# Scores for the row maxima of heads 0 and 1 computed between the last Q and K products, and one subtraction moved in GpSimd's order

## The chip, the cores and the metric

The kernel runs on one core of a Trainium2 chip. The number is the device time of one execution in microseconds. The engines work side by side and wait for each other through semaphores: TensorE (PE, matmuls into the eight PSUM banks), VectorE (DVE), ScalarE (ACT), GpSimd (POOL) and SyncE (SP), which issues most of the DMAs. ScalarE issues some DMAs too.

## The reference, cut to what matters

```python
# x: (2, 1024, 1024), H = 32 heads of HD = 32
xn = _layernorm(x, axis=-1)

# attention on xn
q = (xn @ wq).reshape(b, s, H, HD); k = (xn @ wk).reshape(b, s, H, HD); v = (xn @ wv).reshape(b, s, H, HD)
q = _apply_rotary(q, cos, sin); k = _apply_rotary(k, cos, sin)
scores = jnp.einsum('bqhd,bkhd->bhqk', q, k) * scale
scores = jnp.where(causal[None, None], scores, jnp.finfo(scores.dtype).min)
out = jnp.einsum('bhqk,bkhd->bqhd', jax.nn.softmax(scores, axis=-1), v).reshape(b, s, d) @ wo

# feed-forward on xn: 4-bit weights, (low/high nibble - zero) * scale by groups of 64
w = _dequantize(W_q, scale, zero)
ffn = jnp.einsum('bsi,oi->bso', xn, w)
return x + out + ffn
```

## The kernel before

Every float32 operand of a large product is kept as two float16 parts, high and low, and a product is three matmuls: high by high, high by low and low by high. The program has three stages, each with one function per engine; each engine runs its own function from top to bottom, so the order written in it is the order of its work.

**Stage 1** (`norm_*`) normalises and transposes x into `xnT_h`/`xnT_l` and multiplies V for the first batch entry. It is untouched.

**Stage 2** (`qk_*`) makes Q and K in 32 units n = 0 to 31 (four groups of eight heads; in each group four units of Q, then four of K). A unit is 48 matmuls of 512 columns (lines 982 to 984) into two banks, of four (`banks[2k]`, `banks[2k+1]`, k = n % 2). VectorE multiplies the unit by cosine and sine (`rotate`, lines 881 to 884), GpSimd subtracts and adds these products (lines 812 and 813), ScalarE takes the high half of the result (line 848), VectorE the low half (`rotated_low`, line 861; it runs for unit n-1 in VectorE's round n), and ScalarE sends both to DRAM with four DMAs (`chunk_out`, line 828). Beside this the kernel splits the output and feed-forward weights in 16 jobs: ScalarE the high half (line 836), VectorE the low half (`job_low`, line 936), one job in each of the rounds n = 15 to 30, with SyncE loading and storing it. A job's high half stands on ScalarE behind the four DMAs of its round. SyncE loads heads 0 to 2 of Q and K (lines 690 to 693) after job 11. VectorE copies the identity matrix to float32 (`ident32`, line 964) in round 26, and GpSimd writes the masks and constants (`constants`, lines 786 to 798) ahead of its round 26.

**Stage 3** (`attn_*`) runs over 64 pairs of batch entry and head. For head n TensorE first computes the scores with queries on the partitions, in 12 *segments* of 128 to 512 columns (line 1368), only so that VectorE can take the row maxima (lines 1253 and 1256, `row_maxima` at 1270). The maxima are transposed (`transpose_max`, 1419), copied as a high and a low half (`copy_rows`, ScalarE, 1143; `rows_low`, VectorE, 1276) and put into two extra rows of Q by SyncE (`max_rows`, 991). Then TensorE computes the scores with keys on the partitions, nine *units* u = 0 to 8 (line 1383), ScalarE takes the exponentials (`exps`, 1187), ScalarE and VectorE make their high half (1194, and `high`, the cast of 1152 columns at line 1281), GpSimd the low half in three pieces c = 0, 1, 2 (`low`, two instructions of 768 columns each, line 1100), and TensorE multiplies by V (`pv`, 1411 and 1412). Segments run two heads ahead, and `pv` one head behind.

VectorE's cast for head n stands in its round n+1, behind the first segment maximum of that round; GpSimd's piece c = 2 of head n waits for it (`s_hid`). PSUM allows three banks for segments, so segment s+3 waits for the maximum of segment s. The rest of TensorE's time is filled by *pieces* (24 matmuls, lines 220 to 222) of V for the second batch entry, of the feed-forward product and of the output product; piece p of V is taken from PSUM by ScalarE (`v_high`, 1170) and VectorE (`evacuate`, 1296), and stored by SyncE (`store_piece`, 1011).

After every fourth head a group of four head outputs is split: `group_high` on ScalarE (1153), and `group_low` on GpSimd (1116, 1024 columns), which stands behind pieces 0 and 1 of heads n = 6, 10, ..., 62; TensorE transposes both halves in the next two heads (1426).

Between stage 2 and stage 3's loop, heads 0 and 1 have no earlier head to hide in: their 24 segments stand alone with pieces 0 and 1 of V between them (lines 1433 to 1440), and VectorE does their maxima there (lines 1309 to 1321).

Of the kernel before, what the change touches and what calls it, by code (L numbers as in the profile page):

```python
# [95 lines left out]
def build(nc, x, wq, wk, wv, wo, w_packed, w_scale, w_zero, cos_t, sin_t, out):  # L96
# [10 lines left out]
    with ExitStack() as whole:  # L107
# [91 lines left out]
        def piece(pe, p, acc, chunks):  # L199
# [374 lines left out]
        MAX_AT, SCALE_AT, FIRST_JOB, CONST_AT = 12, 13, 14, 26  # L574
# [107 lines left out]

        def load_qk(sp, n):
# [21 lines left out]
        def qk_sync(sp):  # L705
# [62 lines left out]
            for j in range(JOBS):  # L768
# [5 lines left out]
                if j == 11:  # L774
# [40 lines left out]
        def qk_act(act):  # L815
# [8 lines left out]
            def chunk_out(n, part, ab, src):  # L824
                g, w, tc = n // CH, (n % CH) // TC, n % TC
                scr = q_scr if w == 0 else k_scr
                dst = scr[tc // 2, g * HG:(g + 1) * HG, part, 16 * ab:16 * ab + 16, 512 * (tc % 2):512 * (tc % 2) + 512]
                act.dma_start(dst.rearrange("h i s -> h i s"), src).then_inc(s_st[n % 2], 16)

# [8 lines left out]
            for n in range(NGRP * CH):  # L838
                g, m, k = n // CH, n % CH, n % 2
                if m == 0:  # L840
                    split(g, 1)
                elif m == TC and g + 1 < NGRP:
                    split(g + 1, 0)
                for ab in range(2):
# [4 lines left out]
                wait(act, s_rl, 2 * (n + 1))  # L849
                wait(act, s_rh, 2 * (n + 1))  # L850
                for part, src in ((0, rh), (1, rl)):
                    for ab in range(2):
                        chunk_out(n, part, ab, src[:, k, ab])
                if FIRST_JOB <= n < FIRST_JOB + JOBS:
                    job_high(n - FIRST_JOB)

# [6 lines left out]
        def qk_dve(dve):  # L863
# [78 lines left out]
            for n in range(NGRP * CH):  # L942
# [3 lines left out]
                rotate(n)  # L946
                if n >= 1:
                    rotated_low(dve, n - 1)
                if m == 0 and n > 0:
# [11 lines left out]
                if FIRST_JOB < n <= FIRST_JOB + JOBS:  # L961
                    job_low(n - FIRST_JOB - 1)
                if n == CONST_AT:
                    nc.vector.tensor_copy(ident32, ident[:]).then_inc(s_i32, 1)

        def qk_pe(pe):
# [3 lines left out]
            for n in range(NGRP * CH):  # L970
# [5 lines left out]
                wait(pe, s_pr, n - 1)  # L976
                for ab in range(2):
# [7 lines left out]
                ins.then_inc(s_ps, 1)  # L985

        def attn_sync(sp):
# [48 lines left out]
            max_rows(0)  # L1036
            store_piece(0)
# [55 lines left out]
        def attn_pool(pool):  # L1093
# [29 lines left out]
            for n in range(PAIRS):  # L1123
                if n >= 1:
                    low(n - 1, 2)
                if n >= 2:
# [3 lines left out]
                if high_group(n) is not None:  # L1130
                    group_low(high_group(n))
# [5 lines left out]
        def attn_act(act):  # L1137
            def copy_rows(n):
                wait(act, s_mt, n + 1)
                if n >= 2:  # L1140

                    wait(act, s_mrow[(n - 2) % 4], 32 * ((n - 2) // 4 + 1))
# [420 lines left out]
```

## Time and profile before

| | |
|---|---|
| median of 3 runs | 1337.47 us (1337.22 to 1338.83) |
| profiled execution: time, span | 1337.42 us, 1335.5 us |
| PE busy | 1280.8 us (96%) |
| DVE busy | 1009.3 us (76%) |
| POOL busy | 803.8 us (60%) |
| ACT busy | 782.4 us (59%) |
| mean granted TensorE clock | 0.997 |
| chain that ended last | PE 69%, DVE 14%, ACT 8%, issue 5%, POOL 2%, DMA 1% |

The span runs from the first to the last instruction; 1.9 us of the execution's time lie outside it. Busy shares are averages over the three stages. The chain is the work that ended last, followed back step by step to what released it.

### The profile page before, as it was taken

How to read it: one execution, taken by the hardware profiler on the slowest of the kernel's cores; microseconds unless marked ns; L12 is line 12 of the kernel's file. 1: busy time of each engine (PE TensorE's matmuls, PEld its weight loads, DVE VectorE, ACT ScalarE, POOL GpSimd, SP SyncE). 2: the span in 40 equal slices, each digit the busy share in tenths (PEclk: the TensorE clock that was granted, in tenths of full speed). 3: DMA queues.
4: the chain of work that ended last, by engine and by line, in shares of the span. 5: the costliest groups of instructions: out<-in, count | busy, mean ns of one | idle time of the engine just before them, and what ended most of it. 6: DMA issues, size and time to landing. Idle time of an engine off the chain costs nothing.

```text
span 1335.5 us, 29141 instructions
## 1 busy us (share of the span) xinstructions
PE 1280.8 (96%) x10944; PEld 707.0 (53%) x10944; DVE 1009.3 (76%) x2270; ACT 782.4 (59%) x1327; POOL 803.8 (60%) x552
## 2 busy tenths in 40 slices
PE   3999999999999979999999999999999999999998
PEld 1454444444444435656655665566565665566543
DVE  7896488876665688888888888888888888888221
ACT  4646011112212238888888878788888888887610
POOL 0000224223234228889989889888988998988700
PEclk9999999999999989999999999999999999999999
DMA  7555956525455545557753332442463353331141
GB/s 293 208 171 118 249 172 207 172 78 167 164 166 166 171 69 74 72 109 103 96 159 105 112 97 89 125 150 88 134 206 89 120 166 91 94 91 53 59 148 55
DMA packets 149131, 175.45 MB, mean 131 GB/s; under 512 B 46080, under 2 KB 103424, under 8 KB 148992
## 3 DMA queue, kind: packets, MB, share of 16 engines
q1 hardware_dynamic: 131584, 156.81, 42.6%
q10 hardware_dynamic: 17408, 16.78, 3.9%
q8 instruction: 88, 1.44, 0.5%
q14 instruction: 51, 0.42, 0.1%
HBM read 113.38 MB, written 59.90 MB: 130 GB/s over the span
## 4 chain that ended last, share of the span: by engine, by line
PE 69%; DVE 14%; ACT 8%; issue 5%; POOL 2%; DMA 1%; ACTq 0%; SPq 0%; POOLq 0%; DVEq 0%
PE bank L220 8%; PE bank L221 8%; PE bank L222 8%; PE bank L1368 7%; PE bank L1383 7%; PE bank L982 6%; PE bank L984 6%; PE bank L983 6%; PE bank L1411 5%; PE bank L1412 5%; DVE arena L1256 2%; ACT arena L1187 2%; POOL arena L1100 2%; ACT arena L1194 1%; DVE arena L1281 1%
## 5 line engine op out<-in xcount | busy, mean ns | idle before, releaser
L1100 POOL TENSOR_TENSOR arena<-arena 128x768 f16<-128x768 f32 x384 | 620.6, 1642 | 104.5 <-DVE arena L1281 81.2
L1187 ACT ACTIVATE arena<-bank 128x512 f32<-128x512 f32 x448 | 263.2, 588 | 75.6 <-PE bank L1383 75.1
L1253 DVE CUSTOM_DVE_ANT_0 bank<-bank,arena 128x128 f32<-128x128 f32 (+3 forms) x512 | 242.7, 500 | 83.6 <-PE bank L1368 83.4
L1194 ACT ACTIVATE arena<-arena 128x768 f16<-128x768 f32 (+1 forms) x320 | 248.4, 776 | 6.1
L220 PE MATMUL bank<-wslot,xnT_h 128*128 128x512 f16 x640 | 243.9, 381 | 3.1 <-DVE arena L1296 1.6
L222 PE MATMUL bank<-wslot,xnT_l 128*128 128x512 f16 x640 | 242.9, 380 | 0.0
L221 PE MATMUL bank<-wslot,xnT_h 128*128 128x512 f16 x640 | 242.6, 379 | 0.0
L1368 PE MATMUL bank<-arena 96*128 96x512 f16 (+3 forms) x768 | 220.6, 327 | 13.7 <-DVE arena L1256 13.7
L1383 PE MATMUL bank<-arena 98*128 98x128 f16 (+3 forms) x1152 | 220.6, 272 | 2.6 <-ACT arena L1187 1.1
L812 POOL TENSOR_TENSOR arena<-arena 128x512 f32<-128x512 f32 x32 | 54.5, 1702 | 239.6 <-DVE arena L884 239.4
L982 PE MATMUL bank<-xnT_h,arena 128*128 128x512 f16 x512 | 194.1, 379 | 2.5 <-DVE arena L884 2.5
L983 PE MATMUL bank<-xnT_l,arena 128*128 128x512 f16 x512 | 194.0, 379 | 0.0
L984 PE MATMUL bank<-xnT_h,arena 128*128 128x512 f16 x512 | 194.0, 379 | 0.0
L1256 DVE TENSOR_REDUCE arena<-bank 128x1 f32<-128x512 f32 x256 | 169.2, 683 | 17.9 <-PE bank L1368 17.9
L1411 PEld LDWEIGHTS bank<-arena 128*128 128x128 f16 x2304 | 160.3, 96 | 30.3
L1412 PE MATMUL bank<-arena 128*128 128x65 f16 x2304 | 176.1, 192 | 0.0
L1411 PE MATMUL bank<-arena 128*128 128x65 f16 x2304 | 175.8, 194 | 0.0
L1412 PEld LDWEIGHTS bank<-arena 128*128 128x128 f16 x2304 | 151.4, 98 | 30.2
L1383 PEld LDWEIGHTS bank<-arena 98*128 98x128 f16 x1152 | 91.6, 97 | 66.0 <-ACT arena L1187 17.3
L848 ACT ACTIVATE arena<-arena 128x512 f16<-128x512 f32 x64 | 36.8, 618 | 126.5 <-issue 74.4
L1187 ACT ACTIVATE arena<-arena 128x512 f32<-128x512 f32 x128 | 79.6, 622 | 51.1 <-DVE arena L1262 51.0
L222 PEld LDWEIGHTS bank<-wslot,xnT_l 128*128 128x128 f16 x640 | 61.6, 96 | 77.6 <-issue 1.3
(114 smaller groups left out, 1724.9 us busy)
## 6 DMA issues: line engine op xcount, KB each, us to landing
arena<-v_scr SPq DMA_DIRECT2D x64, 130.0 KB, 2.4
arena<-in_L_attn_x SPq DMA_DIRECT2D x16, 512.0 KB, 7.8
q_scr<-arena ACTq DMA_DIRECT2D x64, 128.0 KB
k_scr<-arena ACTq DMA_DIRECT2D x64, 128.0 KB
w_scr<-arena SPq DMA_DIRECT2D x32, 256.0 KB, 2.2
arena<-q_scr SPq DMA_DIRECT2D x64, 128.0 KB, 2.5
arena<-k_scr SPq DMA_DIRECT2D x64, 128.0 KB, 2.5
wslot<-w_scr SPq DMA_DIRECT2D x16, 512.0 KB, 4.2
```

Source lines behind the costliest of these rows:

```text
L220: pe.matmul(acc[:], xnT_h[:, c, at], w_h, start=(c == 0), stop=False)
L221: pe.matmul(acc[:], xnT_h[:, c, at], w_l, start=False, stop=False)
L222: ins = pe.matmul(acc[:], xnT_l[:, c, at], w_h, start=False, stop=(c == IC - 1))
L982: pe.matmul(acc[:], qk_wh[:, w, c, ab], hi, start=(c == 0), stop=False)
L983: pe.matmul(acc[:], qk_wh[:, w, c, ab], lo, start=False, stop=False)
L984: ins = pe.matmul(acc[:], qk_wl[:, w, c, ab], hi, start=False, stop=(c == IC - 1))
L1100: nc.gpsimd.tensor_tensor(p_l[:, n % 2, cs], p32[:, cs], p_h[:, n % 2, cs], ALU.subtract).then_inc(s_lop, 1)
L1187: act.activation(p32[:, 512 * u:512 * u + 512], src, ACT.Exp, scale=scale).then_inc(s_exp, 1)
L1368: pe.matmul(acc[:, 0:w], q_st[0:KR, k, t * P:(t + 1) * P], k_st[0:KR, k, k0:k0 + w], start=True, stop=True).then_inc(s_a, 1)
L1383: ins = pe.matmul(acc[:, col:col + tiles * P], k_st[0:KR + 2, k, kt * P:(kt + 1) * P], q_st[0:KR + 2, k, t * P:(t + tiles) * P], start=Tru ...
L1411: pe.matmul(acc, p_h[:, n % 2, at:at + P], v, start=(kt == 0), stop=False)
L1412: ins = pe.matmul(acc, p_l[:, n % 2, at:at + P], v, start=False, stop=(kt == t))
```

## The change

**Segments earlier.** The helpers for segments and maxima move out of stage 3 so that both stages can call them. The 24 segments of heads 0 and 1 stand between the matmuls of units 27 to 31, one after every third of a unit's 16 steps of three matmuls, five in each of units 27 to 30 and four in unit 31. Their banks are 7, 4 and 6 in turn (0 to 3 are in use by the units). VectorE does the maxima of unit n+1's segments in its round n: two behind `rotate`, two behind `rotated_low`, the fifth behind `job_low`. Head 0's row maxima are transposed within unit 30, ScalarE's `copy_rows(0)` stands at the end of its round 29, and VectorE's `rows_low(0)` in round 30.

**What has to be ready earlier.** SyncE loads heads 0 to 2 after job 9 instead of 11; `ident32` and `constants` move from round 26 to 25; ahead of unit 27 TensorE waits for `ident32`.

**The last unit's way out.** ScalarE does `v_high(0)` ahead of the high half of unit 31, and the four DMAs of unit 31 are issued by SyncE, behind `max_rows(0)`. VectorE starts stage 3 with the low half of unit 31 and the evacuations of pieces 0 and 1. Pieces 0 and 1 stand together on TensorE, in banks 4 and 6. ScalarE's waits for the stores of Q, K and the jobs move to head 2.

**GpSimd.** `group_low(g)` stands behind piece 2 of the head, in the next round, instead of behind pieces 0 and 1.

```diff
@@ piece
-                    if p < FIRST_T:
+                    if p < 2:
+                        wait(pe, s_max, 2 * NSEG - 1 + p)
+                    elif p < FIRST_T:
                         wait(pe, s_fe, p)
...
-        MAX_AT, SCALE_AT, FIRST_JOB, CONST_AT = 12, 13, 14, 26
+        MAX_AT, SCALE_AT, FIRST_JOB, CONST_AT = 12, 13, 14, 25
+        FIRST_PRE, PRE_SEGMENTS = 27, 5
...
+        def segment_bank(cnt):
+            return (banks[7], banks[4], banks[6])[cnt % 3] if cnt < 2 * NSEG else a_bank[cnt % 3]
+        def piece_bank(p):
+            return turn[0] if p == 0 else f_bank[0]
+        def pre_segments(n):
+            first = PRE_SEGMENTS * (n - FIRST_PRE)
+            return range(max(first, 0), min(max(first + PRE_SEGMENTS, 0), 2 * NSEG))
+        def segment(pe, n, s):
+            t, k0, w, diagonal = SEGMENTS[s]
+            k, cnt = n % 4, NSEG * n + s
+            if s == 0:
+                wait(pe, s_ld[k], 64 * (n // 4 + 1))
+            wait(pe, s_max, cnt - 2)
+            pe.matmul(segment_bank(cnt)[:, 0:w], ...
...
@@ qk_sync
-                if j == 11:
+                if j == 9:
                     wait(sp, s_qwl, 2 * NGRP)
                     for n in range(3):
                         load_qk(sp, n)
...
@@ qk_act
+                if n == NGRP * CH - 1:
+                    v_high(act, 0)
                 for ab in range(2):
                     wait(act, s_rot, 2 * n + ab + 1)
...
-                wait(act, s_rl, 2 * (n + 1))
-                wait(act, s_rh, 2 * (n + 1))
-                for part, src in ((0, rh), (1, rl)):
...
+                if n < NGRP * CH - 1:
+                    wait(act, s_rl, 2 * (n + 1))
+                    wait(act, s_rh, 2 * (n + 1))
+                    for part, src in ((0, rh), (1, rl)):
+                        for ab in range(2):
+                            chunk_out(act, n, part, ab, src[:, k, ab])
                 if FIRST_JOB <= n < FIRST_JOB + JOBS:
                     job_high(n - FIRST_JOB)
+                if n == NGRP * CH - 3:
+                    act.wait_ge(s_const, 7)
+                    copy_rows(act, 0)
...
@@ qk_dve
                 rotate(n)
+                pre = pre_segments(n + 1)
+                if n + 1 == FIRST_PRE:
+                    dve.wait_ge(s_const, 7)
+                if n == NGRP * CH - 1:
+                    row_maxima(dve, 1)
...
+                maxima(0, 2)
                 if n >= 1:
                     rotated_low(dve, n - 1)
+                maxima(2, 4)
+                if n == NGRP * CH - 2:
+                    rows_low(dve, 0)
...
                     job_low(n - FIRST_JOB - 1)
+                maxima(4, PRE_SEGMENTS)
                 if n == CONST_AT:
                     nc.vector.tensor_copy(ident32, ident[:]).then_inc(s_i32, 1)
...
@@ qk_pe
+                pre = list(pre_segments(n))
+                if n == FIRST_PRE:
+                    pe.wait_ge(s_vl0, 16)
+                    pe.wait_ge(s_i32, 1)
...
-                ins.then_inc(s_ps, 1)
+                        if ab == 1 and c == IC - 1:
+                            ins.then_inc(s_ps, 1)
+                        if (IC * ab + c) % 3 == 2 and pre:
+                            cnt = pre.pop(0)
+                            segment(pe, cnt // NSEG, cnt % NSEG)
+                        if n == NGRP * CH - 2 and ab == 0 and c == 3:
+                            transpose_max(pe, 0)
...
@@ attn_sync
             max_rows(0)
+            n = NGRP * CH - 1
+            wait(sp, s_rh, 2 * (n + 1))
+            wait(sp, s_rl, 2 * (n + 1))
+            for part, src in ((0, rh), (1, rl)):
+                for ab in range(2):
+                    chunk_out(sp, n, part, ab, src[:, n % 2, ab])
             store_piece(0)
...
@@ attn_pool
                 if n >= 1:
                     low(n - 1, 2)
+                    if high_group(n - 1) is not None:
+                        group_low(high_group(n - 1))
...
                 low(n, 0)
                 low(n, 1)
-                if high_group(n) is not None:
-                    group_low(high_group(n))
...
@@ attn_dve
-            dve.wait_ge(s_const, 7)
-            for s in range(NSEG):
-                seg_max(0, s)
...
+            rotated_low(dve, NGRP * CH - 1)
+            evacuate(0)
...
@@ attn_pe
-            for n in range(2):
-                filler = piece(pe, n, f_bank[0], range(IC))
-                for s in range(NSEG):
-                    segment(n, s)
...
+            for p in range(2):
+                fill(piece(pe, p, piece_bank(p), range(IC)), IC)
+            pe.wait_ge(s_const, 7)
```

The instructions of the changed program carry its own line numbers: 1081 to 1083 are a unit's matmuls, 706 a segment, 957 to 960 `rotate`, 937 `rotated_low`, 1012 `job_low`, 723 and 726 segment maxima, 1058 the identity's copy, 757 the DMAs of Q and K, 1212 GpSimd's `low`, 1221 its `normalise`, 1228 `group_low`.

TensorE at the start of unit 27, after the change:

```order
L1083 MATMUL bank<-xnT_h,arena 128x512
L1081 MATMUL bank<-xnT_h,arena 128x512 [waits ident32_ready,v_batch0_low_ready,rotation_products_ready]
L1082 MATMUL bank<-xnT_l,arena 128x512
L1083 MATMUL bank<-xnT_h,arena 128x512
L1081 MATMUL bank<-xnT_h,arena 128x512
L1082 MATMUL bank<-xnT_l,arena 128x512
L1083 MATMUL bank<-xnT_h,arena 128x512
L1081 MATMUL bank<-xnT_h,arena 128x512
L1082 MATMUL bank<-xnT_l,arena 128x512
L1083 MATMUL bank<-xnT_h,arena 128x512
L706 MATMUL bank<-arena 128x512 [waits qk_loaded0]
```

The wait for `ident32` stood ahead of the first segment, behind unit 31; it now stands ahead of the whole of unit 27, four units earlier.

VectorE in round 26, before:

```order
L881 TENSOR_TENSOR arena<-bank,arena 128x512 [waits rotated_ready,qk_product_ready]
L882 TENSOR_TENSOR arena<-bank,arena 128x512
L883 TENSOR_TENSOR arena<-bank,arena 128x512
L884 TENSOR_TENSOR arena<-bank,arena 128x512
L861 TENSOR_TENSOR arena<-arena 128x512 [waits rotated_high_ready] x2
L936 SCALAR_TENSOR_TENSOR arena<-arena,w_up 128x1024 [waits split_high_ready]
L964 CAST arena<-ident 128x128
```

and after:

```order
L1058 CAST arena<-ident 128x128
L957 TENSOR_TENSOR arena<-bank,arena 128x512 [waits rotated_ready,qk_product_ready]
L958 TENSOR_TENSOR arena<-bank,arena 128x512
L959 TENSOR_TENSOR arena<-bank,arena 128x512
L960 TENSOR_TENSOR arena<-bank,arena 128x512
L726 TENSOR_REDUCE arena<-bank 128x1 [waits score_segment_ready,constants_ready]
L726 TENSOR_REDUCE arena<-bank 128x1 [waits score_segment_ready]
L937 TENSOR_TENSOR arena<-arena 128x512 [waits rotated_high_ready] x2
L726 TENSOR_REDUCE arena<-bank 128x1 [waits score_segment_ready] x2
L1012 SCALAR_TENSOR_TENSOR arena<-arena,w_up 128x1024 [waits split_high_ready]
L723 ISA bank,arena<-bank,arena 128x128 [waits score_segment_ready]
L723 ISA arena 128x1
```

Two maxima now stand between `rotate` and `rotated_low`, two behind it, and one behind the job's low half; the copy of the identity stands at the end of round 25.

GpSimd around heads 6 and 7, before:

```order
L1100 TENSOR_TENSOR arena<-arena 128x768 [waits probs_high_act_ready] x4
L1116 TENSOR_TENSOR arena<-arena 128x1024 [waits o_high_ready]
L1100 TENSOR_TENSOR arena<-arena 128x768 [waits probs_high_dve_ready,probs_high_act_ready]
L1100 TENSOR_TENSOR arena<-arena 128x768 [waits probs_high_act_ready]
L1109 TENSOR_TENSOR arena<-arena 128x8x32 [waits head_parts_summed]
L1100 TENSOR_TENSOR arena<-arena 128x768 [waits probs_high_act_ready] x4
```

and after:

```order
L1212 TENSOR_TENSOR arena<-arena 128x768 [waits probs_high_act_ready] x4
L1212 TENSOR_TENSOR arena<-arena 128x768 [waits probs_high_dve_ready,probs_high_act_ready]
L1212 TENSOR_TENSOR arena<-arena 128x768 [waits probs_high_act_ready]
L1228 TENSOR_TENSOR arena<-arena 128x1024 [waits o_high_ready]
L1221 TENSOR_TENSOR arena<-arena 128x8x32 [waits head_parts_summed]
L1212 TENSOR_TENSOR arena<-arena 128x768 [waits probs_high_act_ready] x4
```

`group_low`, the row with 1024 columns, has moved past the two instructions of piece 2, whose first waits for VectorE's cast (`probs_high_dve_ready`), and now stands ahead of the next head's pieces 0 and 1.

## Rows read from the trace of the kernel before

**Rows 1.** Windows of 20 us: stretch, length, busy (x instructions), PEclk, DMA share, GB/s.
```profile
460.00:480.00 20.00, 15.16 (x66) 6.50 (x64) 14.76 (x31) 3.34 (x5) 5.59 (x4) 0.91 0.32 102
480.00:500.00 20.00, 17.84 (x88) 8.03 (x87) 15.00 (x44) 9.50 (x16) 4.68 (x3) 0.91 0.45 55
```

**Rows 2.** TensorE in order of time: start, duration, line [idle before <-releaser].
```profile
413.89 0.38 PE L982 MATMUL bank<-xnT_h,arena 128*128 128x512 f16 x1
...
465.47 0.38 PE L984 MATMUL bank<-xnT_h,arena 128*128 128x512 f16 x1
...
471.59 0.39 PE L1368 MATMUL bank<-arena 96*128 96x512 f16 x1 [3.79 <-DVE arena L1256]
...
490.16 0.38 PE L1383 MATMUL bank<-arena 98*128 98x512 f16 x1
```

**Rows 3.** VectorE in order of time, rounds 25 to 27 and round 31.
```profile
410.81 1.28 DVE L861 TENSOR_TENSOR arena<-arena 128x512 f16<-128x512 f32 x2
...
415.92 1.28 DVE L936 SCALAR_TENSOR_TENSOR arena<-arena,w_up 128x1024 f16<-128x1024 f32 x1 [3.83 <-ACT arena L836]
...
419.51 2.35 DVE L861 TENSOR_TENSOR arena<-arena 128x512 f16<-128x512 f32 x2
...
426.89 0.22 DVE L964 CAST arena<-ident 128x128 f32<-128x128 f16 x1
...
466.19 0.68 DVE L881 TENSOR_TENSOR arena<-bank,arena 128x512 f32<-128x512 f32 x1
```

**Rows 4.** GpSimd in order of time, the last of the constants.
```profile
416.02 3.51 POOL L797 MEMSET arena<- 2x4096 f16 x1
```

**Rows 5.** The page's costliest groups: a maximum over 512 columns: busy, mean ns | idle before.
```profile
L1256 DVE TENSOR_REDUCE arena<-bank 128x1 f32<-128x512 f32 x256 | 169.2, 683 | 17.9 <-PE bank L1368 17.9
```

**Rows 6.** ScalarE in order of time, from stage 2 to heads 0 and 1.
```profile
470.96 2.44 ACTq L828 DMA_DIRECT2D k_scr<-arena  x4
...
490.44 0.61 ACT L1170 ACTIVATE arena<-bank 128x512 f16<-128x512 f32 x1 [9.63 <-PE bank L222]
...
492.36 1.08 ACT L1187 ACTIVATE arena<-bank 128x512 f32<-128x512 f32 x2
...
501.98 1.09 ACT L1187 ACTIVATE arena<-bank 128x512 f32<-128x512 f32 x2
```

**Rows 7.** SyncE's DMA issues in order of time.
```profile
480.83 3.36 SPq L991 DMA_DIRECT2D arena<-arena  x2
...
484.77 2.10 SPq L690 DMA_DIRECT2D arena<-q_scr  x1
...
495.86 1.38 SPq L991 DMA_DIRECT2D arena<-arena  x2
```

**Rows 8.** DMA issues by line: count, KB each, median us to landing.
```profile
v_scr<-arena SPq DMA_DIRECT2D x16, 260.0 KB, 8.6
```

**Rows 9.** The cast at line 1281, all of them: duration ns min/median/max.
```profile
L1281 DVE CAST arena<-arena x64: 748/750/2366, 503.4 to 1257.6; 128x1152 f16<-128x1152 f32 x64
```

**Rows 10.** VectorE in order of time, the casts of heads 33 to 36.
```profile
897.69 0.75 DVE L1281 CAST arena<-arena 128x1152 f16<-128x1152 f32 x1
...
909.17 2.35 DVE L1281 CAST arena<-arena 128x1152 f16<-128x1152 f32 x1
...
922.10 0.75 DVE L1281 CAST arena<-arena 128x1152 f16<-128x1152 f32 x1
...
934.35 0.75 DVE L1281 CAST arena<-arena 128x1152 f16<-128x1152 f32 x1
```

**Rows 11.** GpSimd in order of time, from head 34's group_low.
```profile
908.79 2.12 POOL L1116 TENSOR_TENSOR arena<-arena 128x1024 f16<-128x1024 f32 x1
...
911.67 3.24 POOL L1100 TENSOR_TENSOR arena<-arena 128x768 f16<-128x768 f32 x2 [0.76 <-DVE arena L1281]
...
915.44 6.45 POOL L1100 TENSOR_TENSOR arena<-arena 128x768 f16<-128x768 f32 x4
```

**Rows 12.** TensorE in order of time, head 35.
```profile
912.18 0.23 PE L1368 MATMUL bank<-arena 96*128 96x128 f16 x1 [0.49 <-DVE arena L1256]
```

More of the change, by code:

```diff
@@ L681, in y_slot @@
             return (p - FIRST_F) % 3, (p - FIRST_F) // 3, p % 2, (p - FIRST_F) // 2
+        def segment_bank(cnt):
[11 more added lines that the diff above has]
+            wait(pe, s_max, cnt - 2)
+            pe.matmul(segment_bank(cnt)[:, 0:w], q_st[0:KR, k, t * P:(t + 1) * P], k_st[0:KR, k, k0:k0 + w],
+                      start=True, stop=True).then_inc(s_a, 1)
@@ new lines, in transpose_max, with seg_max @@
+        def transpose_max(pe, n):
+            wait(pe, s_mr, n + 1)
+            wait(pe, s_c[1], n - 2)
+            pe.transpose(turn[1][0:QT, 0:P], row_max, ident32).then_inc(s_mt, 1)
+        def seg_max(dve, n, s):
+            t, k0, w, diagonal = SEGMENTS[s]
+            cnt = NSEG * n + s
+            wait(dve, s_a, cnt + 1)
+            if s == 0:
+                wait(dve, s_mr, n - 1)
+            src, dst = segment_bank(cnt)[:, 0:w], mx[:, n % 2, k0 // 512, t:t + 1]
+            if diagonal:
+                nc.vector.tensor_tensor_reduce(src, src, later_keys[:, 512 - w:512], 1.0, -3.0e38,
+                                               ALU.add, ALU.max, dst).then_inc(s_max, 1)
+            else:
+                nc.vector.tensor_reduce(dst, src, AX.X, ALU.max).then_inc(s_max, 1)
@@ L1355, in attn_pe @@
         def attn_pe(pe):
-            pe.wait_ge(s_const, 7)
-            pe.wait_ge(s_i32, 1)
-            pe.wait_ge(s_pr, NGRP * CH - 1)
-            def segment(n, s):
-                t, k0, w, diagonal = SEGMENTS[s]
-                k, cnt = n % 4, NSEG * n + s
-                acc = a_bank[cnt % 3]
-                if s == 0:
-                    wait(pe, s_ld[k], 64 * (n // 4 + 1))
-                wait(pe, s_max, cnt - 2)
-                pe.matmul(acc[:, 0:w], q_st[0:KR, k, t * P:(t + 1) * P], k_st[0:KR, k, k0:k0 + w],
-                          start=True, stop=True).then_inc(s_a, 1)
             def unit(n, u):
@@ L1413, in pv @@
                 ins.then_inc(s_pv, 1)
-            def transpose_max(n):
-                wait(pe, s_mr, n + 1)
-                wait(pe, s_c[1], n - 2)
-                pe.transpose(turn[1][0:QT, 0:P], row_max, ident32).then_inc(s_mt, 1)
             def transpose_group(g, part, bank, free):
```

108 lines of the change are left out of this document (42 added, 66 removed).

## The prediction

> **What bounds the kernel.** I read the page's shares first: TensorE is busy for 96% of the span and holds 69% of the chain. So only TensorE's idle or slow time can be won, and the change must be read where that lies. The windows show two places. The first is the passage from the last Q and K unit into the head loop [rows 1]: in 40 us TensorE is idle for 4.84 + 2.16 = 7.0 us, and the granted clock is 0.91, that is, about 3.6 us in each window at 1.2 instead of 2.4 GHz, which loses 1.8 us twice. What this costs in all is read from the order in time: the last unit's last matmul starts at 465.47, the first head's first unit at 490.16 [rows 2]. Between them stand 48 matmuls of V and 24 segments with 9,216 columns. A matmul of 512 columns takes 0.216 us here (51.8 us for the 240 from 413.89 to the end of the one at 465.47), so 24 segments take 3.9 us and the pieces 10.4: 14.3 of 24.5 us are work, some 10.2 are idle or slow.
>
> The second place is in the loop. VectorE's cast takes 0.75 us as a rule, and up to 2.37 [rows 9]. It is long where GpSimd's `group_low` is running: `group_low` holds from 908.79 to 910.91, the cast starts at 909.17 and ends at 911.52 [rows 10, 11]. VectorE's next maximum is late with it, and TensorE's fifth segment waits, visibly for 0.49 us [rows 12]. Heads measured from cast to cast take 11.48 us (909.17 - 897.69) without a group, 12.93 in the head that follows a long cast, and 12.25 in the next [rows 10]. Both of the latter transpose half a group and differ in nothing but the long cast: it costs 12.93 - 12.25 = 0.68 us. I count it 14 times, for heads 6, 10, ..., 58; head 62's cast is only slightly longer than the rule and no segments are left behind it.
>
> **Part 1: GpSimd's order.** `group_low` leaves the place ahead of the cast, so the cast of head n = 4k+2 starts free and takes 0.75. Gain: 14 x 0.68 = 9.5 us. What is late next? From that cast's start, GpSimd needs 0.9 until piece 2 starts (the cast and a signal), 3.24 for it, 2.1 for `group_low`, 0.57 for the normalisation (915.44 - 911.67 - 3.20) and 6.45 for pieces 0 and 1 [rows 11]: 13.25 us. The next cast is due after 12.25. So it is the new cast that meets GpSimd, by 1.0 us, and as the old one ended 0.6 after GpSimd did, the new one ends 13.87 after the start instead of 13.0: late by 0.87, where the old one was late by 1.6 and cost 0.68. If the cost only begins behind a slack (1.6 - 0.68 = 0.92), the new lateness is just inside it and costs nothing; if the cost is in proportion, 0.68 x 0.87 / 1.6 = 0.37 comes back, and 0.31 x 14 = 4.3 us are left. The segment that waits can only be held by a maximum that is needed at a fixed time, so I hold the slack for the truer picture and take 0.6 x 14 = **8.4 us**; bounds 4.3 and 9.5. GpSimd recovers: its round takes 0.9 + 3.24 + 0.57 + 6.45 = 11.16 against heads of 11.48. `group_low`'s result is needed two heads later.
>
> **Part 2: the passage.** The idle time is to be filled, but three things become late in its place.
>
> TensorE waits for `ident32` ahead of unit 27, which starts at 413.89 [rows 2]. In the old order VectorE ends job 10's low half at 417.1 (415.92 and 1.2 until the next) and the copy costs 0.15 more (the row at 426.89) [rows 3], so the wait ends at 417.3: a new stall of **3.4 us** in a stretch where there was none. After the old stall of 3.79 us [rows 2] the clock fell to the lower level for a while, worth up to 1.8; so 3.4 to 5.2. The five units then take 51.8 and the segments 3.9: stage 2 ends at 473.0 to 474.8, the V pieces 10.4 later, at 483.4 to 485.2, against 490.16.
>
> Whether the copy itself is later depends on round 25's low halves, which now lie beside the constants' long memset of 3.51 us [rows 4]: 1.28 as in the old round 25 [rows 3], up to 3.5 more if GpSimd shut VectorE out. The job's low half at 415.92 ran beside that memset at its usual 1.28, so I take none. The Trainium skill, page "SBUF — State Buffer", section "Who interferes with whom", says that a VectorE instruction with two SBUF inputs collides only with a GpSimd instruction that reads SBUF, which a memset does not; by this the copy is not late either, and the rows agree.
>
> VectorE is the second bound. Its round was: `rotate` 2.4, low halves 2.35 (slowed by GpSimd's rotation beside them, 1.28 when free), 3.83 until ScalarE's DMAs and high half are done, the job's low half 1.2: 9.8 us. Two maxima (683 ns each, 0.6 from start to start) [rows 5] now lie ahead of the low halves, and one behind the job; the two in the middle lie in the 3.83 of waiting. That gives 9.8 + 1.8 = 11.6 us, or 10.5 if the low halves are free, against TensorE's 10.36 + 0.78 = 11.1. Both are near: the first round waits for its second segment (about 12.9 after the stall), four more at 11.5, the row maxima and the extra copy 0.4. So the last `rotate` starts at 417.3 + 12.9 + 46 + 0.4 = 476.6 (474 to 479) against 466.19 [rows 3]. From there: 2.4, row maxima 0.15, low halves 2.35, the four DMAs of unit 30 2.54, piece 0's high half 0.55, two high halves 1.1, piece 1's high half and the table 1.92 (492.36 - 490.44) [rows 6]: 11.0 us. The first exponential starts at **487.6** (485.4, which is as soon as TensorE allows, to 490) against 492.36: a gain of 4.8 us.
>
> Third, what stands behind it. VectorE's evacuation of piece 1 follows the low half of unit 31 and comes some 0.6 us later after the first exponential than before: -0.6. SyncE has unit 31's four DMAs (2.5) and behind them the store of piece 0, head 3's loads (2.10 for the first [rows 7], some 4 in all), head 2's V, and only then `max_rows(1)`. Before, that one was issued 3.5 us after the first exponential and ended 4.9 after it (495.86 + 1.38) [rows 7]; now it is issued at some 6 to 7.6 and ends 1.4 later, while head 1 begins 9.6 after the first exponential (501.98 - 492.36) [rows 6]. Piece 0's store lands 8.6 after its issue [rows 8], that is about 10 after the exponential, and ScalarE's copy of piece 2 wants it at 9.1. Both push head 1 by 0 to 3.5 us: I take 1.8, once, since they overlap. GpSimd's start waits for unit 31's stores too, but it has slack in head 0. Sum of the passage: 4.8 - 0.6 - 1.8 = **2.4 us** (bounds: -1, with the rounds at their longest and the whole 3.5, and +6.3, with TensorE as the only bound).
>
> The last heads (60 to 63) and the output pieces run without segments; TensorE shows no wait that either part would touch, so nothing is counted.
>
> **Sum.** 1337.42 (the profiled execution, 0.05 under the median) - 8.4 - 2.4 = **1326.6 us**.
>
> **Rivals.**
> A. The passage closes fully: no clock loss, VectorE's low halves free, no push of head 1. For it: GpSimd's rotation is half over when they start. Against: two bounds within 0.5 us of each other rarely both stay quiet. It gives 1337.4 - 6.3 - 9.5 = 1321.6, one execution with the loop at its best.
> B. The cast meets GpSimd again in the next head, at a price in proportion. For it: GpSimd's 13.25 against 12.25. Against: the slack argued above. With it 4.3 for the loop and -1 to +2.4 for the passage: 1337.4 - 4.3 - 1 = about 1332.
> C. Slower. The long casts multiply: with the cast of head 4k+3 late, GpSimd starts behind and meets the cast of head 4k+4 as well, whose margin is 0.3 us (11.48 - 11.16). If each of the two costs the old 0.68, a group loses 0.68 more than before: + 9.5, less 2.4 for the passage: 1344.5. It decides from where the new cast is late by as much as the old (1.6, that is, if GpSimd's round were 0.8 longer than read). Nothing in the rows shows such a round.
> D. No change that can be told: B's loop with the passage at its worst and the price in the loop a little higher, some 2 us in all: 1335.5.
>
> **Chances.** The forecast 0.58, A 0.15, B 0.15, D 0.07, C 0.05. A measurement of this kernel tells 0.2%, 2.7 us, from no change; so faster 0.88, same 0.07, slower 0.05. The range is the forecast's own with A and B: 1320.5 to 1333.5.
>
> **What would show it.** In the changed profile: the casts of heads 6, 10, ..., 58 at 0.75 us, and those of heads 7, 11, ... at about 1.6; the head behind the first at 12.25, the one behind the second at 12.25 (forecast) or 12.6 (B); TensorE idle for about 3.4 us ahead of unit 27, released by VectorE's copy of the identity; the first exponential near 487.6, and head 1 begun 10.5 to 12 us behind it. I am wrong if unit 27 starts without a wait, if the last `rotate` starts before 474 or behind 479, or if the cast of a head 4k+3 costs as much as that of a head 4k+2 did.

## The result, and the profile after

The changed kernel takes 1329.29 us (median, 1327.21 to 1331.03) against 1337.47 us: ratio 0.9933, 95% interval 0.9918 to 0.9949. Timed again on two other chips it gave 0.9906 (0.9890 to 0.9922) and 0.9909 (0.9892 to 0.9925). The forecast was 1326.6 us, a ratio of 0.9919. So it is faster by 8 to 13 us, in the range. Whether the time came from where the forecast said is read from the trace.

The page of the kernel after: span, busy time and share of each engine, and the chain that ended last by engine.

```profile
span 1326.7 us, 29140 instructions
...
PE 1278.7 (96%) x10944; PEld 706.7 (53%) x10944; DVE 997.7 (75%) x2270; ACT 782.9 (59%) x1327; POOL 800.4 (60%) x552
...
PE 62%; DVE 19%; ACT 8%; issue 5%; ACTq 3%; DMA 1%; SPq 1%; POOL 0%; POOLq 0%; DVEq 0%
```

TensorE still bounds. The windows of the passage, with the columns of [rows 1]:

```profile
460.00:480.00 20.00, 20.00 (x96) 9.18 (x95) 14.50 (x30) 4.53 (x7) 3.17 (x4) 1.00 0.32 105
480.00:500.00 20.00, 15.72 (x84) 7.20 (x81) 12.21 (x31) 12.62 (x21) 9.09 (x6) 1.00 0.66 105
500.00:520.00 20.00, 19.92 (x180) 11.46 (x181) 15.71 (x43) 15.23 (x27) 15.21 (x11) 0.92 0.62 71
```

The first window was 15.16 us busy at a clock of 0.91 [rows 1] and is now full at 1.00. The second is idle for longer than before, 4.28 us, and a new stretch at a lower clock, 0.92, comes behind it. TensorE's two large waits (start, duration, line, [idle before, released by]):

```profile
417.96 0.59 PE L1081 MATMUL bank<-xnT_h,arena 128*128 128x512 f16 x1 [3.67 <-DVE arena L1058]
...
500.08 0.61 PE L1431 MATMUL bank<-arena 98*128 98x512 f16 x1 [3.37 <-DMA arena<-arena]
```

The second, in head 1 for the row of its maxima, is most of the idle time of the second window. The first is the forecast wait for the identity at unit 27, ahead of these windows. The clock fell behind it too; the windows around it, columns as above:

```profile
400.00:420.00 20.00, 16.33 (x72) 6.99 (x70) 11.19 (x18) 6.61 (x8) 8.70 (x10) 0.95 0.60 173
420.00:440.00 20.00, 20.00 (x93) 9.06 (x92) 11.45 (x23) 2.19 (x3) 4.98 (x4) 0.96 0.45 145
```

The nine matmuls from 417.96 to 421.59 take 3.63 us, where nine at 0.216 take 1.94: 1.7 us more, and 5.4 us with the wait. VectorE and ScalarE in order of time, which answer to [rows 3, 6] (L1058 is the identity's copy, L957 the rotation, L757 the stores of unit 30, L750 a high half, L1286 the exponentials):

```profile
417.60 0.22 DVE L1058 CAST arena<-ident 128x128 f32<-128x128 f16 x1
...
477.42 0.67 DVE L957 TENSOR_TENSOR arena<-bank,arena 128x512 f32<-128x512 f32 x1
...
481.20 2.44 ACTq L757 DMA_DIRECT2D k_scr<-arena  x4
...
486.20 0.61 ACT L750 ACTIVATE arena<-bank 128x512 f16<-128x512 f32 x1 [0.89 <-PE bank L225]
486.83 1.28 ACT L1286 ACT_TABLE_LOAD   x1
488.12 1.09 ACT L1286 ACTIVATE arena<-bank 128x512 f32<-128x512 f32 x2
```

SyncE's queue from unit 31's stores to head 1's row, which answers to [rows 7] (L766 the first of head 3's loads, L1096 the row of head 1's maxima):

```profile
486.20 2.46 SPq L757 DMA_DIRECT2D k_scr<-arena  x4
488.71 0.48 SPq L1116 DMA_DIRECT2D v_scr<-arena  x1
489.29 2.70 SPq L766 DMA_DIRECT2D arena<-q_scr  x1
...
494.36 1.43 SPq L1096 DMA_DIRECT2D arena<-arena  x2
```

The row is issued 6.2 us after the first exponential, where it was 3.5.

In the loop, all casts, then VectorE's casts of heads 34 to 36, then GpSimd from head 34's last piece on (L1228 is `group_low`), which answer to [rows 9 to 11]:

```profile
L1355 DVE CAST arena<-arena x64: 748/750/1962, 501.8 to 1248.4; 128x1152 f16<-128x1152 f32 x64
```
```profile
904.63 0.75 DVE L1355 CAST arena<-arena 128x1152 f16<-128x1152 f32 x1
...
916.87 1.60 DVE L1355 CAST arena<-arena 128x1152 f16<-128x1152 f32 x1
...
929.13 0.75 DVE L1355 CAST arena<-arena 128x1152 f16<-128x1152 f32 x1
```
```profile
905.52 3.25 POOL L1212 TENSOR_TENSOR arena<-arena 128x768 f16<-128x768 f32 x2 [1.24 <-DVE arena L1355]
908.73 2.13 POOL L1228 TENSOR_TENSOR arena<-arena 128x1024 f16<-128x1024 f32 x1
910.82 0.62 POOL L1221 TENSOR_TENSOR arena<-arena 128x256 f32<-128x256 f32 x1
911.39 6.47 POOL L1212 TENSOR_TENSOR arena<-arena 128x768 f16<-128x768 f32 x4
918.62 3.25 POOL L1212 TENSOR_TENSOR arena<-arena 128x768 f16<-128x768 f32 x2 [0.76 <-DVE arena L1355]
```

Head 34's cast is short, head 35's is the stretched one: it ends at 918.47, 0.61 after GpSimd's piece (911.39 + 6.47 = 917.86). Cast to cast is now 12.24 and 12.26 us, where the first of the two was 12.93.

The account of the two profiled executions, from cast 4 and cast 60 (549.19 and 1223.17 before; 548.83 and 1213.93 after): up to cast 4 0.36 us won (0.80 of it in the passage as it is measured below, and 0.44 lost ahead of it), from 4 to 60 673.98 - 665.10 = 8.88 won, behind cast 60 0.44 lost. That is 8.8 us, the difference of the spans.

### The profile page after: what moved, and what is told of

Read it like the earlier page. It is cut to its first block, busy times and chain, and to the rows that moved or that the text cites. A ratio compares the mean times of both kernels' runs of the same rounds, so it can differ in the third digit from the quotient of the medians.

```text
span 1326.7 us, 29140 instructions
## 1 busy us (share of the span) xinstructions
PE 1278.7 (96%) x10944; PEld 706.7 (53%) x10944; DVE 997.7 (75%) x2270; ACT 782.9 (59%) x1327; POOL 800.4 (60%) x552
## 4 chain that ended last, share of the span: by engine, by line
PE 62%; DVE 19%; ACT 8%; issue 5%; ACTq 3%; DMA 1%; SPq 1%; POOL 0%; POOLq 0%; DVEq 0%
PE bank L223 8%; PE bank L224 8%; PE bank L225 8%; PE bank L1431 8%; PE bank L706 7%; PE bank L1459 5%; PE bank L1460 5%; PE bank L1081 4%; PE bank L1082 4%; PE bank L1083 4%; DVE arena L937 3%; ACTq L757 3%; DVE arena L726 2%; ACT arena L1286 2%; DVE arena L1355 1%
## 5 line engine op out<-in xcount | busy, mean ns | idle before, releaser
L1286 ACT ACTIVATE arena<-bank 128x512 f32<-128x512 f32 x448 | 263.3, 588 | 78.9 <-PE bank L1431 78.5
L1286 ACT ACTIVATE arena<-arena 128x512 f32<-128x512 f32 x128 | 79.6, 622 | 41.7 <-DVE arena L1348 41.7
```

Source lines behind the costliest of these rows:

```text
L1286: act.activation(p32[:, 512 * u:512 * u + 512], src, ACT.Exp, scale=scale).then_inc(s_exp, 1)
```

## The experiments

Each stands with its ratio to the kernel before, which ran beside it. Two stretches separate the causes better than the whole time: the **loop**, from cast 4 to cast 60, and the **passage**. The passage is read from the start of rotation 25 (408.41 before, 408.85 after; where it starts differs by up to 2.6 us between executions of whatever kernel), first to ScalarE's table load and then on to cast 4.

| kernel | ratio (95%) | rotation to table | table to cast 4 | loop |
|---|---|---|---|---|
| before | 1 | 82.65 | 58.13 | 673.98 |
| after | 0.9933 (0.9918 to 0.9949) | 77.98 | 62.00 | 665.10 |
| loop_only | 0.9933 (0.9918 to 0.9949) | 82.87 | 58.14 | 665.10 |
| passage_only | 0.9982 (0.9971 to 0.9992) | 77.84 | 58.78 | 674.27 |
| rows_first | 0.9904 (0.9888 to 0.9919) | 77.97 | 59.40 | 665.07 |
| ident_early | 0.9890 (0.9872 to 0.9909) | 74.32 | 59.57 | 665.08 |
| after_again | 0.9906 (0.9890 to 0.9922) | 77.96 | 58.49 | 665.07 |
| both_moves | 0.9897 (0.9882 to 0.9912) | 74.30 | 59.58 | 665.10 |
| both_moves_cast_behind | 0.9896 (0.9880 to 0.9913) | 74.31 | 59.26 | 665.05 |
| group_twice | 1.0089 (1.0074 to 1.0104) | 78.95 | 58.82 | 683.83 |
| after_third | 0.9909 (0.9892 to 0.9925) | 77.94 | 58.42 | 665.10 |
| ident_again | 0.9908 (0.9892 to 0.9925) | 74.31 | 59.73 | 665.06 |
| group_small | 0.9885 (0.9869 to 0.9902) | 77.91 | 58.33 | 664.47 |
| cast_behind_old | 0.9998 (0.9987 to 1.0009) | 83.05 | 58.73 | 674.26 |

**The two parts apart.** loop_only is the kernel before with GpSimd's new order; passage_only is the changed kernel with the old one:

```
                 low(n - 1, 2)
+                if high_group(n - 1) is not None:
+                    group_low(high_group(n - 1))
...
-                if high_group(n) is not None:
-                    group_low(high_group(n))
```

> The kernel before, with group_low behind piece 2 and nothing else. Theory (the whole gain is the loop's): heads 5 to 60 take 0.67 us less per group of four, as in the changed kernel's trace (8.9 us between the casts of heads 4 and 60), so about 1328.6 to 1329 us; the casts of heads 6, 10, ... fall to 0.75 us and those of 7, 11, ... rise to 1.6. Rival (the two parts help each other, the passage has a real gain of its own): only 5 to 6 us of the gain are here, 1331.5 to 1332.5.

> The changed kernel with group_low back in its old place. Theory: the passage gains 4.2 us up to the first exponential and gives back 3.0 us at head 1, where TensorE waits for the maxima rows, and 1 to 1.3 us in a lower clock behind that wait; so 1336.5 to 1337.5, no change that can be told. Rival (the passage gains what the prediction had): 1335.

Measured: 1329.93 and 1335.85 us beside 1338.34 for the kernel before. The loop's whole gain is in loop_only, to the hundredth the same 665.10, and nothing of it in passage_only. The two are consistent with a plain sum: the loop's 8.9 us and the passage's 2.4 (1.1 to 3.9, by its ratio) make 11.3, and the changed kernel gained 9.0, 12.6 and 12.2 by its three ratios. In passage_only head 1 waits 1.32 us for its row and the clock stays at 1.00, so the 3.0 us and the lower clock that I expected there, from the first profile, did not come.

**Head 1's row.** In rows_first SyncE issues the row of head 1's maxima ahead of head 3's loads (`max_rows(1)` moved up, in head 0):

```
+                if n == 0:
+                    max_rows(1)
...
-                if n + 1 < PAIRS:
+                if 1 <= n and n + 1 < PAIRS:
```

> The changed kernel, with SyncE issuing the maxima rows of head 1 ahead of head 3's loads and head 2's V. Theory (the order on SyncE holds head 1): the issue moves from 494.4 to about 492.0, the wait of 3.4 us ahead of head 1 falls to 1 us or less and the clock does not drop, 3.3 to 4.3 us faster than the changed kernel: 1325 to 1326. Rival (the rows land late because the DMA queues are full of unit 31's stores and the store of piece 0, whatever their place): 1 us or less.

The row went out at 491.36 and head 1 did not wait for it. Another wait came in the place, for head 3's load of K, which now stands behind the row; TensorE, rows_first:

```profile
498.26 0.39 PE L706 MATMUL bank<-arena 96*128 96x512 f16 x1 [1.45 <-DMA arena<-k_scr]
```

From table to cast 4 it takes 59.40 us, more than the 58.4 to 58.5 of the changed kernel's two later executions. So the order of the queue moves the wait and removes nothing; its ratio is that of after_again and after_third. That 1325.91 us lies where the theory had put it is luck: the changed kernel itself took 1325.88 us when it was run again.

**The wait at unit 27.** ident_early issues the identity's copy on VectorE at the end of round 20 instead of 25.

```
-                if n == CONST_AT:
+                if n == 20:
```

> The changed kernel, with the identity's copy at the end of VectorE's round 20 instead of 25. TensorE's wait of 3.7 us ahead of unit 27 goes. Theory (once it waits no more, VectorE's and ScalarE's rounds set the end of the passage, and the first round alone gets shorter): the first exponential comes 1.5 to 2.5 us earlier, 1327 us. Rival (TensorE sets it): 3.7 us plus the lost clock, 5 us earlier, 1324. Second rival (head 1's wait for the rows hides it): no change.

The wait of 3.67 us is gone, and with it the lower clock (1.00 in both windows from 400 to 440 us). The last rotation starts 65.9 us after rotation 25 and not 68.6, and the table is loaded 3.7 us earlier, more than the 1.5 to 2.5 of the theory. What TensorE then waits for is the bank that VectorE's evacuation gives back. TensorE, then VectorE, both of ident_early (L937 the low halves, L1370 the evacuation):

```profile
485.40 0.39 PE L223 MATMUL bank<-wslot,xnT_h 128*128 128x512 f16 x1 [3.35 <-DVE arena L1370]
```
```profile
482.84 1.29 DVE L937 TENSOR_TENSOR arena<-arena 128x512 f16<-128x512 f32 x2 [3.66 <-ACT arena L920]
484.05 1.28 DVE L1370 SCALAR_TENSOR_TENSOR arena<-bank,arena 128x512 f16<-128x512 f32 x2
```

The evacuation stands behind the last unit's low halves, and these behind ScalarE's stores and high half. The wait at this place is 3.35 us where it was 0.64 in the changed kernel, 2.7 more. Table to cast 4 grew by only 1.1 us against after_again, since part of the wait lies ahead of the table's load (TensorE stands idle from 482.05, the load starts at 483.85): some 2.5 us are left in the profile. Since 1322.65 us was a larger gain than the profile could explain, I ran it again beside the changed kernel.

> The changed kernel as it is, beside the next one on one chip. It gave 0.9933 and 0.9906 of the kernel before on two chips; here again 0.990 to 0.994.

> The changed kernel with the copy of the identity at the end of round 20 in place of 25, a second time. Theory (the wait of 3.7 us at unit 27 goes and comes back only in part): 2 to 4 us under the changed kernel. Rival (the difference of 6.7 us seen the first time was between chips and executions, not the edit, since in the second call the changed kernel came within 1.5 us of the kernel with both moves): the same within 1 us.

1325.88 and 1326.72 us: no difference that the times can tell, so the second expectation's rival holds for the 6.7 us. Some 2.4 us show in all four executions with the early copy (133.6 to 134.0 us from rotation 25 to cast 4, against 136.2 to 136.6 for passage_only, after_again, after_third and group_small), but an interval of 2.2 us to either side doesn't show them in the time. The two profiled executions say where they went: ident_again wins 2.3 us in the passage over after_third, reaches rotation 25 1.4 us later, and loses 1.7 behind cast 60, where its clock fell (see *The end*).

> The changed kernel as it is, beside the next three on one chip. It should give 0.993 to 0.994 of the kernel before, that is 1329 us, and the stretch from cast 4 to cast 60 should again be 665.1 us.

> The changed kernel with two moves together: the row of head 1's maxima goes out ahead of the loads of head 3 on SyncE, and the copy of the identity runs at the end of round 20 of projection units rather than 25. Theory (the passage is one chain in which each wait hides part of the next): with the identity early, head 1's wait was only 0.47 us, so the early row adds at most 0.5 to 1 us to it, and the kernel is 1322 us (1320 to 1324), 6 to 8 us under the changed kernel. Rival (two waits that stand apart): the gains of the two runs add, 6.7 and 3.4 us, which gives 1319 us. Rival (the early row takes the place of head 3's loads and their wait comes instead, as in the run with the row alone, where TensorE waited 1.45 us for k_scr): no better than the identity alone or worse, 1322.7 to 1324 us.

1325.88 and 1324.41 us: the gains of 6.7 and 3.4 us that the expectation had taken from the first runs do not add. Both moves together are 1.5 us better than the changed kernel in the median, inside the uncertainty, and table to cast 4 is 59.58 us for ident_early's 59.57, so the early row adds nothing to the early copy. No version was shown to beat the changed kernel.

The same executions correct a reading of the first profile. Head 1's wait in after_third, and the row's issue there:

```profile
498.25 0.39 PE L1431 MATMUL bank<-arena 98*128 98x512 f16 x1 [1.36 <-DMA arena<-arena]
```
```profile
494.54 1.43 SPq L1096 DMA_DIRECT2D arena<-arena  x2
```

The issue ends at 495.97 and head 1 starts 2.3 us later; in the first profile it ended at 495.79 and head 1 started 4.3 us later. The wait of 3.37 us and the clock of 0.92 behind it (1.00 in after_third's same window) belong to that execution: in the five others with the copy and the row in their places (passage_only, after_again, after_third, group_twice, group_small) the wait is 1.19 to 1.52 us.

**What the long cast costs.** Two theories stood: the maxima queued behind the cast hold TensorE, or GpSimd's own last piece. cast_behind_old is the kernel before with two maxima ahead of the cast instead of one:

```
-                maxima(0, 1)
+                maxima(0, 2)
                 if n >= 1:
                     high(n - 1)
-                maxima(1, 2)
```

> The kernel before, with both first maxima of head n+2 ahead of the cast on VectorE in each round (before, one stood ahead and one behind), and nothing else changed: the group's low half stays ahead of the last piece and still stretches the cast of heads 6, 10, .. to 2.35 us. Theory (TensorE loses 0.67 us at each stretched cast because the maximum behind the cast comes late; its waits were 0.49 and 0.17 us for that instruction): most of 14 times 0.67 us goes though the cast is as long as before, 4 to 9 us, 1329 to 1334 us. Rival (GpSimd's own last piece is late by the group's 2.12 us, and its buffer is what counts): 0, 1338 us, and the stretch from cast 4 to cast 60 stays at 674.0 us.

The time and the loop did not move, as the rival had it, but the rows do not show the rival's cause. VectorE, then TensorE, cast_behind_old, head 35:

```profile
910.66 1.29 DVE L1256 TENSOR_REDUCE arena<-bank 128x1 f32<-128x512 f32 x2 [0.35 <-PE bank L1367]
911.87 2.38 DVE L1281 CAST arena<-arena 128x1152 f16<-128x1152 f32 x1
...
914.84 1.28 DVE L1256 TENSOR_REDUCE arena<-bank 128x1 f32<-128x512 f32 x2
```
```profile
915.58 0.28 PE L1367 MATMUL bank<-arena 96*128 96x256 f16 x1 [0.86 <-DVE arena L1256]
```

The second maximum is no longer late, but the third is, and TensorE waits one segment later for it: 0.86 us once, where it waited 0.49 [rows 12] and 0.17 more. It is VectorE's whole queue behind the cast that is late, so which maximum stands first does not matter.

> The kernel with both moves, and in each round of attention both first maxima of head n+2 stand ahead of the cast of head n-1's last piece on VectorE, where before one stood ahead of it and one behind. Theory (what holds TensorE at a stretched cast is the maximum queued behind the cast, since its bank of scores is not given back): no gap between casts depends on the cast any more, the 16 gaps of 12.25 us that are left become about 11.5, which gives 9 to 12 us: 1311 to 1314 us. Rival (the gap of 12.25 us in every second round has another cause, such as the normaliser on GpSimd or the order of TensorE's own work): no change for the gaps, 1321 to 1323 us. Rival (TensorE waits for the cast itself, or for GpSimd's low half behind it): the cast stands one maximum later, 0.7 us or so per head is lost, 1330 us or more.

1324.0 us, loop 665.05: nothing either. The 12.25 us of the heads that transpose half a group stay, though from 600 to 1200 us TensorE waits there only 13 times, 2.4 us in all, so they are its own work, and my expectation of 9 to 12 us was wrong.

**The dose.** group_twice runs the group's subtraction twice, group_small on 64 of its 1024 columns:

```
+                nc.gpsimd.tensor_tensor(o_l, o32[:, g % 2].rearrange("p t h d -> p (t h d)"), o_h, ALU.subtract).then_inc(s_gt, 1)
+                wait(pool, s_gt, g + 1)
```

> The changed kernel with the subtraction of a group of four heads on GpSimd done twice in a row (the same result is written twice). That adds 2.14 us on GpSimd once in four heads, ahead of the last group's end, and the cast of VectorE that meets it is held up 2.1 us longer: 1.60 us would be about 3.7. Theory (slack): TensorE has 0.85 to 0.93 us of slack at such a cast, which the changed kernel has already used; every further microsecond counts in full, 2.1 us in each of 14 groups: 29 us, 1358 us. Rival (in proportion, 0.42 us for each us of the cast, which is 0.67 for 1.60 us in the kernel before): 0.9 us per group, 13 us, 1342 us. Rival (the changed kernel's casts have more slack than the one before had, because the group's work now stands behind the last piece): less than 7 us, under 1336 us.

> The changed kernel with GpSimd's subtraction of a group on 64 of 1024 columns only (0.2 us or so in place of 2.13; the other columns of the low half are left out of the output). Theory (the group in its new place is wholly hidden: GpSimd then waits 0.76 us for the next head's cast, and doubling it cost 2.13 - 0.76): nothing in the stretch from cast 4 to cast 60, 665.1 us, and 1 to 2 us at the end, where the last group is waited for: 0.998 to 0.999 of the changed kernel. Rival (the cast of heads 7, 11, .. still costs in its stretched form, 1.60 for 0.75 us): 0.2 to 0.4 us per group come back, 3 to 6 us, and cast 4 to cast 60 falls to 660 to 662 us.

group_twice took 1350.02 us, 24 more than after_again: 18.8 in the loop, 1.34 per group, and 5 behind cast 60 (112.7 us there, 117.7 now). Of these, 2.2 are TensorE's longer wait for the last group (3.19 us for 0.99), and most of the rest is a lower clock behind it (0.83 from 50 to 70 us behind cast 60). Neither number of mine fits, since the cast took 2.20 us and not 3.7. VectorE, ScalarE, and GpSimd's three low halves there, group_twice:

```profile
924.50 2.20 DVE L1358 CAST arena<-arena 128x1152 f16<-128x1152 f32 x1
```
```profile
924.61 0.60 ACT L1289 ACTIVATE arena<-bank 128x512 f32<-128x512 f32 x1 [1.94 <-POOL arena L1213]
```
```profile
L1213 POOL TENSOR_TENSOR arena<-arena x3: 1640/1640/2162, 924.4 to 928.2; 128x768 f16<-128x768 f32 x3
```

The cast meets a GpSimd piece that began at 924.4 and is held to its end at about 926.05; it then runs, and it is the next piece that is stretched, 2.16 us for 1.64. So the cast was held for one GpSimd instruction, though more stood queued. What now costs is GpSimd itself: ScalarE's next exponential waits 1.94 us for the buffer that GpSimd reads. A sum made afterwards fits: of the 2.13 us added, the 0.76 that GpSimd idled ahead of head 35's last piece are free, and 2.13 - 0.76 = 1.37 is what a group costs (1.34 measured).

group_small gives back 0.63 us in the loop, nearly all of it at heads 7 and 11 (12.26 and 12.25 us behind their casts, for 12.54 and 12.53), and 0.6 behind cast 60. From head 14 on the group is hidden fully. Beside it the kernel before loses 673.98 - 664.47 = 9.51 us in the loop, which is the forecast's 14 x 0.68 = 9.5.

## Why the prediction was right, and where a step was not

**Part 1, the long casts.** As forecast: head 34's cast back at 0.75, GpSimd's round 905.52 - 904.63 + 12.34 = 13.23 us (forecast 13.25), the new long cast ended 13.84 after the start of the cast before it (13.87). The slack held and rival B fell: a cast late by 0.85 costs nothing. From head 7 on the heads fit one line, cost = lateness - 0.92: 1.60 late cost 0.67 (before, heads 14 to 58), 1.21 late cost 0.29 (after, heads 7 and 11, casts of 1.96 and 1.94 us), 0.85 cost 0. Heads 6 and 10 of the kernel before do not fit it: casts of 2.00 us, 1.25 late, cost 0.7 (12.59 us to the next cast, 11.88 after). These casts come 0.36 us later in their round to begin with (11.84 us behind the cast before, not 11.48), behind an evacuation that waits for ScalarE; 1.25 + 0.36 - 0.92 would give the 0.7, an estimate that no run tests. The term was 8.4 of 9.5 and came at 8.88. It was a little low because I took off 0.08 a group as a hedge, 1.1 us, where only heads 7 and 11 cost anything (0.6). Rival C needed a third long cast; there is none.

**Part 2, the stall at unit 27.** Forecast 3.4 us at a start of 417.3; measured 3.67, start 417.96. With the lower clock behind it, 5.4 us were lost, where the forecast allowed 3.4 to 5.2. The low halves of round 25 (411.25) took 1.28 us beside the memset (409.60 to 413.11) and the copy was not held. The rule that I weighed there (the Trainium skill, page "SBUF — State Buffer", section "Who interferes with whom": a VectorE instruction with two SBUF inputs collides only with GpSimd instructions that read SBUF) agrees with it.

**VectorE as the second bound.** The last rotation was forecast at 476.6 and came at 477.42: one round of 13.6 us from the start of rotation 26 and four of 11.3 to 11.8; the first exponential at 488.12 for 487.6. In every kernel with the new passage and the copy in round 25, rotation to table is 77.8 to 78.0 us (one 78.95), 4.7 less than before, for the 4.8 forecast. ident_early shows that the stall did cost: 3.7 us of it reach the table when it goes.

**The push of head 1: the step that was mis-sized.** I counted 0.6 for the evacuation and 1.8 for head 1's row and piece 2, -2.4 together. From table to cast 4 the changed kernel takes 58.3 to 58.5 us in three later executions (58.8 in passage_only and group_twice), and the old passage 58.13, 58.14 and 58.73: a push of 0.2 to 0.7. So the passage is worth some 4.2 to 4.5 us by the profiles (3.0 in group_twice), and not 2.4. In the execution profiled first the push was 3.9, because head 1's matmuls began 2 us later behind the row's issue and the clock fell to 0.92, so that only 0.80 us of the passage were left there. I had bounded that push at 3.5.

That the time came out near the sum is in part luck. The three ratios of the changed kernel, less the loop's 8.9 us, leave 0.1, 3.7 and 3.3 us for the passage, 2.4 in the mean, and passage_only gives 2.4 (1.1 to 3.9), where its own profile has 4.2. What takes the rest is not shown. Stretches that the change does not touch differ by as much: rotation 25 starts up to 2.6 us earlier or later, and the end is 1.7 us longer in some executions.

**The end.** I counted nothing behind the loop, and TensorE's work there did not change: its last matmul starts 108.45 us behind cast 60 before, after and in passage_only. The 0.44 us of the account lie behind VectorE's last instruction (108.87 in all three). TensorE does wait in that stretch, alike before and after, for the last group's low half and then for ScalarE; TensorE, after:

```profile
1265.09 0.62 PE L1468 MATMUL bank<-ident,arena 128*128 128x128 f16 x8 [1.00 <-POOL arena L1228]
1266.91 0.38 PE L223 MATMUL bank<-wslot,xnT_h 128*128 128x512 f16 x1 [1.21 <-ACT xnT_l L1270]
```

The group's wait is what group_small takes away for its 0.6 us. Behind these waits the clock stays at 1.00 in nine of the 14 profiled executions, which take 111.8 to 112.8 us behind cast 60. It is 0.91 in the 20 us window in loop_only, rows_first, both_moves and ident_again, which take 114.0 to 114.4. The waits there are the same, and ident_early and ident_again are one kernel with and without it, so these 1.7 us are not the work of an edit, and they are as large as what the small edits of the passage were to show.

Rival A (1321.6) asked for the passage to close. Taking the stall at unit 27 away does not close it: in ident_early a wait comes back at the evacuation.

## What to carry to other kernels

An operation that holds up another engine cost here only what exceeded the slack of the queue behind it, so read the slack from two instances with and without the hold (1.60 late, 0.67 lost: 0.92 of slack), at the place where it is used, since heads 6 and 10 had less, and place the operation where the lateness stays below it. Such a gain repeats: nine profiled executions have a loop of 665.05 to 665.10 us; a gain at a one-time passage, with small transfers on its path, must be read from several, because the first profile here showed 0.8 of some 4 us. Before a wait in a chain is removed, look for the next releaser: three edits here moved a wait and shortened nothing that the time could tell.

## What the runs showed of the chip

- A VectorE cast that meets a GpSimd subtraction was held to that instruction's end and no further; in group_twice, where more stood queued, the next GpSimd instruction was the one that was stretched (2.16 for 1.64 us). The Trainium skill, page "SBUF — State Buffer", section "Who interferes with whom", says of a VectorE instruction in a 2-port mode, which it says a cast can enter, that whoever issues first keeps the shared ports for the whole instruction and the other is blocked. The rows agree: the cast of 916.87 ended at 918.47, for a piece that ended at 917.86. I had expected the hold to grow with the queue, and it does not.
- The same pair of 2 KB transfers of head 1's row, issued at the same place, was followed by head 1's first matmul 4.3 us after the issue's end in one execution and 1.7 to 2.3 in the five others with head 3's loads ahead of it. What made it late was not settled.
- VectorE's low halves (two instructions) took 1.28 us in round 26, 2 us behind the end of GpSimd's rotation, 1.72 and 1.75 in rounds 27 and 28, where they met its second instruction, and 2.67 and 2.66 in rounds 29 and 30, where they met its first. In the last two GpSimd's second instruction was stretched as well, 1.71 and 1.72 us for 1.27, so these two took turns. Which one is held first went by the order of their starts: in round 25 of the kernel before, the low halves started at 410.81 and took 1.28 us, and GpSimd's subtraction, started at 410.96, took 2.25 for 1.26. So the prediction's "1.28 when free" was read from a row that was not free but ahead.
- After a wait of TensorE of the same length the granted clock fell in some executions and not in others: behind the waits of 1.0 and 1.2 us at the end it was 0.91 in four and 1.00 in eight, and behind the wait of 3.2 to 3.4 us at the evacuation 0.91 (the window from 480 to 500 us) in ident_early and both_moves and 1.00 in ident_again and both_moves_cast_behind.
